# A cubic on ScalarE in place of VectorE reciprocals for the Fourier attention scores

### What does this kernel compute?

```python
# per batch b (8) and head h (8): q, k are (256, 16)
diff = q[:, :, :, None, :] - k[:, :, None, :, :]
near0 = jnp.abs(diff) < 1e-08
safe = jnp.where(near0, jnp.float32(1.0), diff)
s = jnp.where(near0, R, jnp.sin(R * safe) / safe)
score = jnp.prod(s, axis=-1)                  # product over the 16 lanes
a4 = score ** 4
attn = a4 / (jnp.sum(a4, axis=-1, keepdims=True) + EPS)
out = jnp.einsum('bhqk,bhkd->bhqd', attn, v)
```

### What does the change do?

`den_f` is centred near one by another constant of the near reciprocal, and its reciprocal is taken by a cubic in the form line times bowl: line = LINE - den_f, bowl = (den_f + BOWL)^2 + FLOOR, score = num_f * line * bowl, with the cubic's gain put into the power of R that the first square scales by. ScalarE makes the line and the bowl in three passes over 128x512. GpSimd's products `den_pair` and `num_x` and the product with the reciprocal go, and two products of 128x512 come behind the next head's last fold of denominators. VectorE's two reciprocals per head go. The diff, without the declarations of tiles and semaphores:

```diff
-NEAR_RECIP = float(0x7EF311C7)
+NEAR_RECIP = float(0x7EB50000)
+LINE, BOWL, FLOOR, GAIN = 1.0305907726287842, -0.5152953863143921, 0.2652903199195862, 14.196002006530762
...
             nc.gpsimd.memset(magic_col[:, 0:1], MAGIC).then_inc(consts_set, 1)
             nc.gpsimd.memset(magic_col[:, 1:2], -MAGIC).then_inc(consts_set, 1)
             nc.gpsimd.memset(recip_col[:, :], -NEAR_RECIP).then_inc(consts_set, 1)
+            nc.gpsimd.memset(cubic_col[:, 0:1], LINE).then_inc(consts_set, 1)
+            nc.gpsimd.memset(cubic_col[:, 1:2], BOWL).then_inc(consts_set, 1)
+            nc.gpsimd.memset(cubic_col[:, 2:3], FLOOR).then_inc(consts_set, 1)
             for j in range(NOP):
                 nc.gpsimd.memset(k_op[j][:, :, :], 1.0).then_inc(op_one, 1)
             nc.gpsimd.memset(v_ext[:, :, :, :], 1.0).then_inc(v_set, 1)
             nc.gpsimd.memset(w_pad[:, :, :], 0.0).then_inc(wp_zero, 1)
             nc.gpsimd.iota(iota[:, :, :], pattern=[[0, NT], [1, E1]], base=0, channel_multiplier=0,
                            allow_small_or_imprecise_dtypes=True).then_inc(r_iota, 1)
-            pool.wait_ge(consts_set, 5)
+            pool.wait_ge(consts_set, 8)
 
             def layer_scale(k, b):
 
...
 
                 return nc.gpsimd.tensor_tensor(dst, src[:, :, 0:n], src[:, :, n:2 * n], ALU.mult)
 
-            def ratios(i):
-
-                pool.wait_ge(num_x_done, i + 1)
-                pool.wait_ge(rec_done, 2 * i + 2)
-                wait(pool, sq_done, i)
-                nc.gpsimd.tensor_tensor(ratio[:, :, :], num_x[:, :, :], rec_pair[:, :].unsqueeze(1).to_broadcast([P, 2, L]),
-                                        ALU.mult).then_inc(ratio_ready, 1)
+            def score(i):
+
+                pool.wait_ge(line_made, i + 1)
+                pool.wait_ge(num_f_done, i + 1)
+                nc.gpsimd.tensor_tensor(line, num_f, line, ALU.mult).then_inc(num_line_done, 1)
+                pool.wait_ge(num_line_done, i + 1)
+                pool.wait_ge(bowl_made, 2 * i + 2)
+                nc.gpsimd.tensor_tensor(bowl, line, bowl, ALU.mult).then_inc(ratio_ready, 1)
 
             def quotient(i):
 
                 j = i % 2
                 pool.wait_ge(taken["dC"], 2 * i + 2)
                 wait(pool, scale_done, i)
+                wait(pool, den_f_done, i)
                 fold(den8, den[j], 2 * L).then_inc(den8_done, 1)
                 pool.wait_ge(taken["nC"], 2 * i + 2)
+                wait(pool, num_f_done, i)
                 fold(num8, num[j], 2 * L).then_inc(num8_done, 1)
                 side(2 * i + 2)
 
...
                 pool.wait_ge(den8_done, i + 1)
                 nc.gpsimd.tensor_tensor(den8, den8, scale_f, ALU.mult).then_inc(den_scaled, 1)
                 pool.wait_ge(den_scaled, i + 1)
-                fold(den_f[:, :, :], den8, L).then_inc(den_f_done, 1)
-                pool.wait_ge(den_f_done, i + 1)
+                wait(pool, line_made, i)
+                fold(den_f, den8, L).then_inc(den_f_done, 1)
                 if i:
-                    ratios(i - 1)
-                wait(pool, rec_done, 2 * i)
-                nc.gpsimd.tensor_tensor(den_pair[:, :], den_f[:, 0, :], den_f[:, 1, :], ALU.mult).then_inc(den_pair_done, 1)
+                    score(i - 1)
                 pool.wait_ge(num8_done, i + 1)
                 nc.gpsimd.tensor_tensor(num8, num8, scale_f, ALU.mult).then_inc(num_scaled, 1)
                 pool.wait_ge(num_scaled, i + 1)
-                fold(num_f[:, :, :], num8, L).then_inc(num_f_done, 1)
-                pool.wait_ge(num_f_done, i + 1)
-                nc.gpsimd.tensor_tensor(num_x[:, :, :], num_f[:, :, :], den_f[:, ::-1, :], ALU.mult).then_inc(num_x_done, 1)
+                fold(num_f, num8, L).then_inc(num_f_done, 1)
 
             layer_scale("in", 0)
             for s in (1, 0):
...
                 if 0 <= t - 1 < NPAIR:
                     share_out(t - 1)
                 if t == 3:
-                    ratios(NHEAD - 1)
+                    score(NHEAD - 1)
                 if 2 <= t < NSLOT - NUNIT:
                     side(NUNIT + t)
                 if t % 4 == 0 and 2 <= (t + 4) // 4 < B:
...
             load(w_qk_sb[:, :], w_qk, s_w2, 1)
             load(w_v_sb[:, :], w_v, s_w2, 1)
 
-            act.wait_ge(consts_set, 5)
+            act.wait_ge(consts_set, 8)
             act.wait_ge(s_rpow, 4)
 
             def two(a):
...
                 nc.scalar.activation(scale_f.bitcast(U32), den8.bitcast(I32), ACT.Abs,
                                      bias=recip_col[:, 0:1]).then_inc(scale_done, 1)
 
+            def make_bowl(i, part):
+
+                if part == 0:
+                    act.wait_ge(den_f_done, i + 1)
+                    wait(act, sq_done, i)
+                    nc.scalar.activation(bowl, den_f, ACT.Square, bias=cubic_col[:, 1:2]).then_inc(bowl_made, 1)
+                else:
+                    act.wait_ge(bowl_made, 2 * i + 1)
+                    nc.scalar.activation(bowl, bowl, ACT.Identity, bias=cubic_col[:, 2:3]).then_inc(bowl_made, 1)
+
+            def make_line(i):
+
+                act.wait_ge(den_f_done, i + 1)
+                wait(act, ratio_ready, i)
+                nc.scalar.activation(line, den_f, ACT.Identity, bias=cubic_col[:, 0:1], scale=-1.0).then_inc(line_made, 1)
+
             def first_square(i):
 
                 act.wait_ge(ratio_ready, i + 1)
                 wait(act, w4_ready, i)
-                nc.scalar.activation(score2[:, :, :], ratio[:, :, :], ACT.Square, scale=r_pow[:, 3:4]).then_inc(sq_done, 1)
+                nc.scalar.activation(score2[:, :, :], bowl, ACT.Square, scale=r_pow[:, 3:4]).then_inc(sq_done, 1)
 
             def second_square(i):
 
...
                     first_num(u + 1)
                 if u % 2 == 1 and 0 <= u - 7 < 2 * NHEAD:
                     copy_av((u - 7) // 2)
+                if u % 2 == 0 and 0 <= u - 4 < 2 * NHEAD:
+                    make_line((u - 4) // 2)
+                    make_bowl((u - 4) // 2, 1)
                 side(u, 1)
                 if this:
                     sines(u, "nB")
...
                     near_reciprocal((u - 2) // 2)
                 if u % 2 == 1 and 0 <= u - 5 < 2 * NHEAD:
                     first_square((u - 5) // 2)
+                if u % 2 == 1 and 0 <= u - 3 < 2 * NHEAD:
+                    make_bowl((u - 3) // 2, 0)
                 side(u, 2)
                 if nxt:
                     sines(u + 1, "nA")
...
                 a = r_col[:, 0:1] if n == 0 else r_pow[:, n - 1:n]
                 if n:
                     dve.wait_ge(s_rpow, n)
-                nc.vector.tensor_tensor(r_pow[:, n:n + 1], a, a, ALU.mult).then_inc(s_rpow, 1)
+                nc.vector.scalar_tensor_tensor(r_pow[:, n:n + 1], a, GAIN if n == 3 else 1.0, a, ALU.mult,
+                                               ALU.mult).then_inc(s_rpow, 1)
 
             def tile(n):
                 return h[:, bass.ds(n, 1), :].rearrange("p a c -> p (a c)")
...
                 d = den[u // 2 % 2][:, u % 2, :]
                 nc.vector.scalar_tensor_tensor(d, pair[PAIR[c]][:, :], 1.0, d, ALU.mult, ALU.mult).then_inc(taken[c], 1)
 
-            def divide_one(n):
-
-                i, cols = n // 2, slice(n % 2 * P, (n % 2 + 1) * P)
-                dve.wait_ge(den_pair_done, i + 1)
-                wait(dve, ratio_ready, i)
-                nc.vector.reciprocal(rec_pair[:, cols], den_pair[:, cols]).then_inc(rec_done, 1)
-
             def slot(u):
                 this, nxt = 0 <= u < NUNIT, 0 <= u + 1 < NUNIT
                 if this:
...
                     times_den(u + 1, "dA", act_done["d0"])
                 if this:
                     times_den(u, "dC", taken["dB"])
-                if 3 <= u < NUNIT + 3:
-                    divide_one(u - 3)
                 side(u, 2)
                 if this:
                     times_num(u, "nB", taken["nA"])
```

More of the change, by code:

```diff
@@ L138, in build @@
         head = sb("head", [P, 4, 2, L])
-        num_f, den_f, num_x, ratio = (head[:, i] for i in range(4))
-        den_pair = sb("den_pair", [P, L])
-        rec_pair = sb("rec_pair", [P, L])
+        num_f, den_f, line, bowl = (head[:, i] for i in range(4))
+        cubic_col = sb("cubic_col", [P, 3])
         score2 = sb("score2", [P, 2, L])
@@ L206, in build @@
         den_scaled = sem("den_scaled"); num_scaled = sem("num_scaled"); den_f_done = sem("den_f_done")
-        den_pair_done = sem("den_pair_done"); num_x_done = sem("num_x_done")
-        num_f_done = sem("num_f_done"); rec_done = sem("rec_done")
+        bowl_made = sem("bowl_made"); line_made = sem("line_made"); num_line_done = sem("num_line_done")
+        num_f_done = sem("num_f_done")
         ratio_ready = sem("ratio_ready"); sq_done = sem("sq_done"); w4_ready = sem("w4_ready")
```

### Where does the old version spend its time?

The page is one execution under the profiler, slowest core; times in us unless marked ns, Lnnn a source line. Parts: engine busy times, 40 slices in busy tenths (PEclk is TensorE's granted clock), DMA queues, the critical chain, the costliest instruction groups (busy, mean ns, idle before and its releaser), DMA issues.

```text
span 1491.7 us, 17307 instructions
## 1 busy us (share of the span) xinstructions
PE 1072.2 (72%) x4820; PEld 516.8 (35%) x4820; DVE 1209.6 (81%) x1560; ACT 1004.6 (67%) x1499; POOL 1140.9 (76%) x925
## 2 busy tenths in 40 slices
PE   4565766666676667676767676666677699999998
PEld 3112322222232223222322232212222466666666
DVE  0799999989988998899889998998999556564343
ACT  2676777777777777787777777777767566554332
POOL 3399899998998899899989998999979946542000
PEclk9999999999999999999999999999999899999999
DMA  2400000000000000000000000000000000000000
GB/s 69 100 8 25 11 6 20 15 9 7 23 14 8 7 24 12 8 6 21 12 8 12 18 13 6 13 18 9 7 5 1 2 1 3 1 1 1 8 8 15
DMA packets 29077, 20.79 MB, mean 14 GB/s; under 512 B 6572, under 2 KB 25622, under 8 KB 28982
## 3 DMA queue, kind: packets, MB, share of 16 engines
q1 hardware_dynamic: 28406, 19.43, 4.8%
q10 hardware_dynamic: 576, 0.26, 0.1%
HBM read 12.33 MB, written 7.34 MB: 13 GB/s over the span
## 4 chain that ended last, share of the span: by engine, by line
PE 39%; DVE 27%; issue 20%; ACT 7%; POOL 6%; SPq 1%; DVEq 0%; DMA 0%; POOLq 0%; ACTq 0%
DVE num L949 17%; PE pair L1332 11%; DVE rec_pair L963 6%; PE pair L1494 4%; PE pair L1482 4%; PE pair L1344 4%; PE pair L1174 3%; ACT den L647 2%; DVE den L956 2%; PE pair L1304 2%; PE pair L1429 2%; PE pair L1388 2%; PE pair L1402 2%; ACT pair L660 2%; POOL eight L441 1%
## 5 line engine op out<-in xcount | busy, mean ns | idle before, releaser
L1332 PE MATMUL pair<-q_op,k_op 10*128 10x512 bf16 x2048 | 532.5, 603 | 381.7 <-DVE num L949 306.5
L956 DVE SCALAR_TENSOR_TENSOR den<-pair,den 128x1024 f32<-128x1024 f32 x384 | 461.2, 1216 | 59.3 <-PE pair L1332 56.6
L660 ACT ACTIVATE pair<-pair 128x1024 f32<-128x1024 f32 x384 | 381.9, 1006 | 143.2 <-PE pair L1332 142.1
L949 DVE SCALAR_TENSOR_TENSOR num<-pair,num 128x1024 f32<-128x1024 f32 x384 | 443.0, 1198 | 27.0 <-ACT pair L660 27.0
L1332 PEld LDWEIGHTS pair<-q_op,k_op 10*128 10x128 bf16 x2048 | 96.7, 100 | 742.6 <-DVE num L949 422.2
L647 ACT ACTIVATE den<-pair 128x1024 f32<-128x1024 f32 x128 | 131.1, 1024 | 125.0 <-PE pair L1332 125.0
L441 POOL TENSOR_TENSOR eight<-eight 128x1024 f32<-128x1024 f32 x64 | 150.3, 2349 | 68.7 <-ACT eight L666 68.5
L419 POOL TENSOR_TENSOR head<-eight 128x512 f32<-128x512 f32 x128 | 162.9, 1273 | 10.0
L419 POOL TENSOR_TENSOR eight<-den 128x1024 f32<-128x1024 f32 x64 | 150.9, 2358 | 9.4 <-DVE den L956 9.4
L419 POOL TENSOR_TENSOR eight<-num 128x1024 f32<-128x1024 f32 x64 | 154.4, 2412 | 1.8 <-DVE num L949 1.8
L450 POOL TENSOR_TENSOR eight<-eight 128x1024 f32<-128x1024 f32 x64 | 150.7, 2355 | 0.0
(11 more groups left out here) (203 smaller groups left out, 1475.7 us busy)
## 6 DMA issues: line engine op xcount, KB each, us to landing
k_op<-k_pieces SPq DMA_DIRECT2D x256, 12.0 KB
q_op<-q_pieces SPq DMA_DIRECT2D x256, 12.0 KB
q_pieces<-piece SPq DMA_DIRECT2D x48, 64.0 KB, 1.5
k_pieces<-piece SPq DMA_DIRECT2D x48, 64.0 KB, 1.6
xs<-in_x SPq DMA_DIRECT2D x16, 64.0 KB, 2.6
w_sb<-in_w SPq DMA_DIRECT2D x1, 1024.0 KB
out<-h SPq DMA_DIRECT2D x4, 256.0 KB, 2.3
q_op<-in_q_rows SPq DMA_DIRECT2D x16, 40.0 KB
```

The lines of the kernel that those rows point to most:

```text
L660: nc.scalar.activation(a[:, :], a[:, :], ACT.Sin).then_inc(act_done[c], 1)
L949: nc.vector.scalar_tensor_tensor(n, pair[PAIR[c]][:, :], scale, n, ALU.mult, ALU.mult).then_inc(taken[c], 1)
L956: nc.vector.scalar_tensor_tensor(d, pair[PAIR[c]][:, :], 1.0, d, ALU.mult, ALU.mult).then_inc(taken[c], 1)
L1332: mm = nc.tensor.matmul(a[:, t * 512:(t + 1) * 512], k_op[j][r:r + ROWS, lane, par * P:(par + 1) * P], q_op[j][r:r + ROWS, :, lane, :], st ...
```

### What were the times without the change?

| what | value |
|---|---|
| time, median of 3 runs | 1491.84 us |
| the profiled execution's own time | 1493.49 us |
| its span | 1491.7 us |
| VectorE (DVE) busy | 1209.6 us (81%) |
| GpSimd (POOL) busy | 1140.9 us (76%) |
| TensorE (PE) busy | 1072.2 us (72%) |
| ScalarE (ACT) busy | 1004.6 us (67%) |
| mean granted TensorE clock | 0.995 |

### What was expected?

It took GpSimd with its wait, 16.3 us per head, as the limit and, with waits growing a little, a period of 16.7 us: 0.8 us times 62 heads is 50 us, giving 1442 us, range 1405 to 1492.

### Did it help?

Change in run time: +0.55%.

The kernel became slightly slower: 1499.19 us, the median of 4 runs (1499.02 to 1499.38), against 1490.88 us, the median of 4 runs (1489.69 to 1492.23), for the kernel before. The ratio is 1.0055 (95% interval 1.0042 to 1.0067). The profiled execution has a span of 1497.2 us.

What follows compares the result with a forecast made beforehand.

Steps and rivals of the forecast that it cites:

- the gain of 0.8 us per head: Attention stage: period per head falls from roughly 17.5 to 16.7 us; over 62 heads 50 us, giving 1442 us.
- GpSimd's limit: Attention stage: GpSimd at 15.2 us per head plus 1.07 us wait for ScalarE's scale, 16.3 us, prevents the full 1.9 us gain.
- the 1.9 us of reciprocals per head: VectorE, attention stage: removing two reciprocals of 942 ns per head cuts its busy time from 16.4 to 14.5 us.
- two of the passes: ScalarE, ahead of an even slot's first sine: two added passes fit into 2.16 us of idling for a PE fill.
- the third pass: ScalarE, odd slot, ahead of a sine VectorE needs: near 0.71 us, eats part of what the reciprocal gave back.
- Its way to a slower kernel: First square: score ready 1.27 us later stalls ScalarE's queue, delaying sines; 0.5 us per head more, about 1524 us; slower 0.12.

### Why was the prediction wrong?

The forecast was 1442 us, 50 us faster; the kernel took 1499.2 us, 8.3 us slower. The main cause is the first bowl pass on ScalarE: it stands in the odd slot (the second of a head's two) between the first square and the sine that VectorE needs next, so this sine came 0.83 us later, more than the 0.58 us by which the removed reciprocal had held VectorE behind the sine. With that one pass moved behind the slot's last sine, all work kept, the kernel took 1479.6 us, 19.6 us less.

The runs give a ledger (the runs of the kernel before beside them agree within 1.1 us). The kernel before without its reciprocals, a constant 1 in their place, took 1462.4 us, 27.5 us less. With the change's work on GpSimd as well, but without the three ScalarE passes, it took 1468.8 us, 6.5 us more. With the passes, the changed kernel took 1499.2 us, 30.4 us more; 19.6 us of that is the place of the first bowl pass. The other 10.8 us are not split further: the line pass and the second bowl pass ahead of the even slot's sines, and what the moved bowl pass still costs at its later place.

So the step that failed is the gain of 0.8 us per head, 50 us in sum: the forecast took the reciprocals' time as given back up to GpSimd's limit and the three passes as nearly free. The runs showed 27.5 us for the reciprocals and 30.4 us for the passes. Point by point:

- The forecast took the 1.9 us of reciprocals per head as time on the path, since VectorE was 94% busy, and let only GpSimd's limit keep the gain down. That was wrong. A share of 94% did not mean that the reciprocals lay on the path. In even slots VectorE started 0.06 us behind the sine that it needed, so its reciprocal there had filled a wait (without the reciprocals these slots stayed at 8.7 us in the median); in odd slots the room was 0.58 us. Taken out alone they gave 27.5 us of 120.6. Even that is not the room alone. One even slot of each batch, in which VectorE also prepares the next batch's arguments, went from 12.2 to 10.0 us, because that preparation, moved in time, ran shorter beside GpSimd; the odd slot behind GpSimd's layer scale went from 7.9 to 9.6 us.
- It put GpSimd, with its wait for ScalarE's scale pass, at 16.3 us per head and let that set the new period. That was wrong too. The wait stretches with the period: with one of the two score products left out GpSimd had 1.27 us less work per head, 81 us in sum, but its waits ahead of the scaling of the denominators grew from 112.3 to 146.9 us and those for VectorE's numerators from 19.5 to 54.6 us, and the kernel gained 6.9 us. The chain of waits, which named GpSimd for 41% of the changed kernel, stayed in GpSimd's own queue across such waits and did not show what its work is worth; with that one product left out it named GpSimd for 3%.
- It let two of the passes fit into ScalarE's idle time ahead of the even slot's first sine, by a slot in which that was 2.16 us. That slot was not typical: in the median of the even slots (16 to 111) ScalarE idled 1.12 us there, and the two passes took 1.32 us from start to end in the changed kernel (647.05 to 648.37 us of its trace). The sine ended 0.32 us later in the median (4.18 against 3.86 us behind VectorE's last product).
- It let the third pass eat part of what the reciprocal gave back in the odd slot: right in place, wrong in size. It took 0.83 us against 0.55 us gained, and plain odd slots went from 7.94 to 8.22 us. About 0.3 us of the 0.83 is not the pass as such: a pass of the same size, without a bias column and writing a tile of its own, moved the sine 0.53 us when it was added to the kernel before, and cost little there (1493.3 us against 1490.1, a ratio of 1.0011 with an interval of 1.0002 to 1.0021), since the 0.58 us of room hid it.
- Its way to a slower kernel was a stall of ScalarE's queue at the first square, because the score is ready later. A stall came, mainly in the odd slot behind GpSimd's layer scale, once in a batch: 16.6 us of waits in the whole span, 9.7 of them there. With one score product left out it was 3.8 us, none there, and the kernel 6.9 us faster. But the later score is not its only cause: with the reciprocals alone taken out, where GpSimd makes the score as early in its queue as before, the square waited 16.7 us, 11.3 of them there, in a kernel 27.5 us faster than the one before.

### What carries over to other kernels?

- In a pipeline of in-order queues, busy time does not tell what removing work is worth. A first estimate is the time by which its engine comes late for its input: measure the gap from the end of the producer's instruction to the start of the consumer's, slot by slot, over all slots and not in one (here 0.06 and 0.58 us against reciprocals of 0.94 us; by these gaps an estimate of 41 us over 64 heads, where 27.5 were measured).
- Work moved to the engine with the lowest share is cheap where that engine waits, or where the consumer comes late anyway; ahead of the pass that others wait for, it delays them, and the place within one slot was worth 19.6 us here.
- A chain of waits that follows a semaphore back into an engine's own queue can name an engine that merely waits as well (41% for GpSimd here); taking out a piece of its work shows what it is worth (6.9 us for 81 us).

### What did the runs show of the hardware?

Some of VectorE's instructions whose operands lie in SBUF alone took very different times by what GpSimd did meanwhile (not the reciprocals, which kept to 0.93 to 0.95 us through the stage). Before the change the clip of the arguments (L817) ran beside a running GpSimd product and ended 0.29 us behind it; both engines' timelines:

```profile
681.02 2.34 POOL L441 TENSOR_TENSOR eight<-eight 128x1024 f32<-128x1024 f32 x1 [0.63 <-ACT eight L666]
...
681.23 2.42 DVE L817 TENSOR_SCALAR prep<-prep 128x512 f32<-128x512 f32 x1
```

After the change it fell into GpSimd's wait for the scale:

```profile
685.04 0.42 DVE L843 TENSOR_SCALAR prep<-prep 128x512 f32<-128x512 f32 x1
...
686.42 2.35 POOL L449 TENSOR_TENSOR eight<-eight 128x1024 f32<-128x1024 f32 x1 [1.57 <-ACT eight L670]
```

The same clip took 2.42 us beside GpSimd and 0.42 us beside nothing. With the reduction ahead of it (2.29 us before, 1.34 after, in the median), that shortened the even slot in which it stands, once per batch, from 12.2 to 9.7 us on average. This gain is not the reciprocals' own time, but it came with taking them out, which moved VectorE's work against GpSimd's: with the reciprocals alone left out that slot took 10.0 us, the reduction 0.72 and the clip 1.79 us in the median. It hid part of the loss. In the other direction a small addition over 16 columns on VectorE (the denominators of the attention output) took 1.72 us (658.34 to 660.06) beside a GpSimd product that ran from 657.68 to 660.03, where before the change it took 0.31. The Trainium skill, "SBUF — State Buffer", section "Who interferes with whom", says that a VectorE instruction in a two-port mode contends with GpSimd for a shared port pair, which whoever issues first holds for its whole instruction while the other blocks, and that one with two SBUF inputs contends with a GpSimd instruction that reads SBUF. The trace agrees, with the clip's 2.42 against 0.42 us; in which mode the clip ran, no run here shows.

ScalarE's passes of the score over 128x512 took 0.71 to 0.72 us with a bias or scale column and 0.61 to 0.62 us without. The Trainium skill, "ScalarE: Activation LUTs", section "What ACT_TABLE_LOAD costs", gives about 280 ns plus 0.833 ns per column for the form with a bias column, by an estimate 0.71 us here, and 93 ns less without it; the trace agrees.
